# Cross-attention block on eight cores: context values of the last quarters made in the change of layers and in the two units behind it, feed-forward weights split in units 10 to 15, maxima in groups of four

## The chip, the cores and the metric

One Trainium2 chip, eight cores. Every core runs the same program on its own 256 of the 2048 tokens as queries; nothing is exchanged between cores. The metric is the device time in microseconds of the slowest core, the median over runs. TensorE has a clock of two levels, 1.2 and 2.4 GHz; the profile gives the granted clock as a share of full speed.

## What is computed

A transformer block of three parts, each with a layer norm before it and a residual after it. All in float32:

```python
x = _attn(_ln(x, g1, b1), _ln(x, g1, b1), Wq1, Wk1, Wv1, Wo1, bo1) + x   # self: 2048 keys
x = _attn(_ln(x, g2, b2), context, Wq2, Wk2, Wv2, Wo2, bo2) + x          # cross: 1601 keys of width 192
x = _geglu_ff(_ln(x, g3, b3), Wp, bp, Wf, bf) + x                        # 256 -> 2048 -> 1024 -> 256

def _attn(xq, xc, Wq, Wk, Wv, Wo, bo):
    q, k, v = xq @ Wq, xc @ Wk, xc @ Wv        # 16 heads of 64
    scores = jnp.einsum('bnhd,bshd->bhns', q, k) * scale
    out = jnp.einsum('bhns,bshd->bnhd', softmax(scores), v)
    return out @ Wo + bo
```

## The kernel before, in words

**Units and slots.** A unit is a pair of heads in one layer: units 0 to 7 are the self-attention, 8 to 15 the cross-attention. A unit goes through its keys in tiles of 128, 16 tiles in the first layer and 13 in the second; the place of a tile in its unit is called a slot here. In each slot TensorE makes the scores of one tile for both heads (`scores`, L528 and L534), ScalarE takes exp of them (`probs`, L738), GpSimd adds them up over the tiles (`sums`, L501), and every second slot TensorE multiplies the probabilities of the last two tiles with the values (`weighted_values`, L548, into the bank `attn_out`).

**Jobs.** All else that a unit needs is cut in jobs that `unit_jobs` lays in the slots of the unit ahead: for unit T = u + 1 the query projection (q, L627), four key chunks (k, L603, 512 wide in the first layer and 400 in the second), eight pairs of maxima (max, L566: scores of a key chunk against 128 queries, reduced by VectorE at L864), and the transpose of the maxima (row, L631), which SyncE copies into the last row of the query tile (L439) ahead of the unit's first scores. Values are made in quarters of 256 columns (two units each), one value job (v, L616) for two key tiles: 8 jobs in the first layer, 7 in the second, the last of which has one tile. sum and y belong to the unit before: sum of the probabilities and its reciprocal (L645, L932), and the output projection (L653, added at L941).

**Split numbers.** Matmul operands are held as a high and a low part. For keys and queries ScalarE copies the high part from the bank (L775, L780), then VectorE subtracts it from the bank for the low part (L927); only then is the bank free. Weights are split by VectorE alone with `split` (a cast, L849, and a subtraction, L851).

**Order.** `STEPS` lists all jobs once; each engine walks the list in that order and waits on semaphores only. On VectorE the maxima of a step come first, then key jobs of steps before it (`late`), then the rest. Between units 7 and 8 the change of layers stands: sum and y of unit 7, layer norm 2, the queries, maxima and row of unit 8, with the 14 value jobs of quarters 4 and 5 laid between them. The values of quarters 6 and 7 are made in slots 7, 8, 9 and 11 of units 10 to 13.

**Banks.** PSUM has eight banks: two for scores, one for `attn_out`, three that the maxima take in turn, and two for all other jobs (four between units, when the two score banks are used too). A job waits until the job that had its bank last has been taken out of it.

**The end.** The feed-forward weights are loaded in unit 14 (3 MB, over the first value buffer and the context) and split on VectorE in 12 pieces of 128x512, one in each of the slots 0 to 11 of unit 15. After unit 15 come sum, y, layer norm 3, and the feed-forward (L712, L693).

## Time and profile before

| | us |
|---|---|
| median of 3 runs | 607.31 (606.54 to 608.09) |
| time of the profiled execution | 608.31 |
| its span, slowest core (core 5) | 606.2 |
| spans of the eight cores | 602.2 to 606.2 |
| TensorE busy | 560.2 (92%) |
| VectorE busy | 384.1 (63%) |
| ScalarE busy | 291.5 (48%) |
| GpSimd busy | 290.3 (48%) |

A row of a timeline begins with the start in us from the start of the span, then the duration, the engine, the line of the kernel, the instruction, and how often it stands in a row; in brackets is the idle time of the engine before it and what ended it. Matmuls are pipelined: one takes 0.28 us from its start to its end, and the next starts after 0.12, so the time that a group takes on TensorE is read from start to start. Unit boundaries can be found by the copies of `attn_out` (L812), which start at 387.11, 412.15, 441.50, 469.84, 499.19, 527.52 and 549.73 us for units 8 to 14.

### The profile page before, as it was taken

The page shows a single profiled execution, that of the slowest core. Times are in us where ns is not written, and L with a number is a line of the kernel's source. Part 1 is how long each engine was busy: PE and PEld are TensorE (multiplying, and loading weights), DVE is VectorE, ACT ScalarE, POOL GpSimd, SP SyncE. Part 2 cuts the span into 40 slices and gives each one's busy share as a digit, 9 for nine tenths or more (in the row PEclk, how much of TensorE's full clock was granted, in tenths as well). Part 3 has the DMA queues.
Part 4 walks back from the last instruction along what each step waited for, and adds up shares of the span by engine and source line. Part 5 has one row for each costly group of instructions (what it writes and reads, how often), then busy time and mean ns, then how long its engine had stood idle before and what let it go on. Part 6 is the DMA issues. An engine that isn't in the chain of part 4 may idle for free.

```text
span 606.2 us, 9636 instructions; the slowest of 8 cores (602.2 to 606.2 us)
## 1 busy us (share of the span) xinstructions
PE 560.2 (92%) x3550; PEld 410.9 (68%) x3550; DVE 384.1 (63%) x671; ACT 291.5 (48%) x558; POOL 290.3 (48%) x228
## 2 busy tenths in 40 slices
PE   1689999999999999999999889999999999999468
PEld 1558676777767777676677676667776777666357
DVE  5875836658375673838644437587575847588944
ACT  1525546464554645545463444646464555544231
POOL 5420665545455554556681006575554636477300
PEclk9999999999999999999999869999999999999859
DMA  8421202022021311203100203213030302080000
GB/s 226 127 49 53 72 18 69 21 62 52 10 70 28 69 36 35 64 10 87 44 15 2 68 0 73 54 36 90 11 73 9 73 10 56 23 248 11 1 1 18
DMA packets 21052, 31.40 MB, mean 52 GB/s; under 512 B 3085, under 2 KB 13454, under 8 KB 20750
## 3 DMA queue, kind: packets, MB, share of 16 engines
q1 hardware_dynamic: 21006, 30.79, 19.6%
q8 instruction: 29, 0.48, 0.3%
q14 instruction: 17, 0.14, 0.1%
HBM read 15.53 MB, written 0.26 MB: 26 GB/s over the span
## 4 chain that ended last, share of the span: by engine, by line
PE 84%; DVE 8%; ACT 4%; DMA 2%; issue 2%; SPq 0%; DVEq 0%
PE attn_out L548 18%; PE work L603 13%; PE work L616 12%; PE scores L528 12%; PE max_scores L566 9%; PE scores L534 8%; PE work L653 2%; DMA v_sb<-x 2%; PE scores L616 2%; PE work L627 2%; PE max_scores L712 2%; PE work L645 1%; DVE part_max L864 1%; DVE xn_hi L849 1%; DVE xn_lo L851 1%
## 5 line engine op out<-in xcount | busy, mean ns | idle before, releaser
L501 POOL TENSOR_TENSOR sums<-sums,probs 128x512 f32<-128x512 f32 (+1 forms) x194 | 250.4, 1291 | 138.1 <-ACT probs L738 132.3
L738 ACT ACTIVATE probs<-scores 128x512 f32<-128x512 f32 (+1 forms) x232 | 136.5, 598 | 126.6 <-PE scores L534 121.7
L864 DVE TENSOR_REDUCE part_max<-max_scores 128x1 f32<-128x512 f32 (+2 forms) x256 | 149.2, 627 | 59.6 <-PE max_scores L566 57.6
L528 PE MATMUL scores<-q_hi,k_both 128*128 128x256 f32 (+1 forms) x464 | 134.6, 313 | 0.0
L548 PE MATMUL attn_out<-probs,v_sb 128*64 128x256 f32 (+1 forms) x928 | 126.2, 391 | 0.4 <-ACT probs L738 0.3
L534 PE MATMUL scores<-q_lo,k_one 65*128 65x256 f32 (+1 forms) x464 | 120.7, 283 | 0.7 <-DMA q_lo<-max_rows 0.7
L528 PEld LDWEIGHTS scores<-q_hi,k_both 128*128 128x128 f32 (+1 forms) x464 | 87.2, 188 | 48.1 <-issue 29.5
L775 ACT CAST k_both<-work 64x512 fp32r<-64x512 f32 (+2 forms) x122 | 64.9, 532 | 52.3 <-PE work L603 51.4
L534 PEld LDWEIGHTS scores<-q_lo,k_one 65*128 65x128 f32 (+1 forms) x464 | 87.4, 188 | 2.0 <-issue 0.9
L927 DVE TENSOR_TENSOR k_both<-work,k_both 64x512 fp32r<-64x512 f32 (+2 forms) x122 | 76.6, 628 | 19.0 <-ACT k_both L775 16.6
L548 PEld LDWEIGHTS attn_out<-probs,v_sb 128*64 128x64 f32 (+1 forms) x928 | 56.9, 136 | 42.8 <-issue 15.6
L501 POOL TENSOR_TENSOR sums<-probs 128x512 f32<-128x512 f32 x16 | 21.0, 1312 | 117.8 <-ACT probs L738 117.8
L566 PE MATMUL max_scores<-k_both,q_hi 64*128 64x512 f32 (+2 forms) x256 | 65.7, 481 | 6.1 <-ACT k_both L775 3.3
L787 ACT COPY v_sb<-work 128x512 f32<-128x512 f32 (+1 forms) x51 | 29.1, 573 | 55.9 <-PE work L616 55.8
L927 DVE TENSOR_TENSOR q_lo<-work,q_hi 64x256 fp32r<-64x256 f32 x30 | 12.6, 421 | 58.0 <-ACT q_hi L780 57.8
L566 PEld LDWEIGHTS max_scores<-k_both,q_hi 64*128 64x128 f32 x256 | 26.7, 189 | 27.8 <-ACT k_both L775 5.7
L616 PE MATMUL work<-w_v_parts,xn_hi 128*128 128x256 f32 x232 | 42.7, 286 | 0.0
L603 PE MATMUL work<-xn_hi,w_k 128*128 128x512 f32 x116 | 38.6, 414 | 0.0
L932 DVE RECIPROCAL sum_recip<-work 128x256 f32<-128x256 f32 x14 | 24.6, 1758 | 19.0 <-PE work L645 19.0
L616 PEld LDWEIGHTS work<-w_v_parts,xn_hi 128*128 128x128 f32 x232 | 33.6, 189 | 2.2 <-issue 2.2
L603 PE MATMUL work<-ctx_hi,w_k 128*128 128x400 f32 (+1 forms) x64 | 25.6, 400 | 0.0
L603 PEld LDWEIGHTS work<-xn_hi,w_k 128*128 128x128 f32 x116 | 19.7, 189 | 7.9 <-issue 5.3
(136 smaller groups left out, 654.7 us busy)
## 6 DMA issues: line engine op xcount, KB each, us to landing
k_one<-k_both SPq DMA_DIRECT2D x64, 128.0 KB, 2.3
k_one<-k_both SPq DMA_DIRECT2D x48, 100.0 KB, 2.2
w_qk<-wqk SPq DMA_DIRECT2D x16, 256.0 KB, 3.6
v_sb<-x SPq DMA_DIRECT2D x4, 512.0 KB, 9.5
w_v<-wv SPq DMA_DIRECT2D x8, 256.0 KB, 3.9
w_o<-wo SPq DMA_DIRECT2D x16, 128.0 KB, 2.1
v_sb<-wp SPq DMA_DIRECT2D x1, 2048.0 KB, 10.2
k_one<-k_both SPq DMA_DIRECT2D x16, 100.5 KB, 2.3
```

Of the source, the lines that this page charges most:

```text
L501: nc.gpsimd.tensor_tensor(acc, probs[0:rows, (g - 1) % RING, :] if t == 1 else acc, probs[0:rows, g % RING, :], ALU.add).then_inc(sums_add ...
L528: nc.tensor.matmul(dst, k_both[b][a][:, cut], q_hi[b][a][:, :], start=True, stop=False)
L534: last = nc.tensor.matmul(dst, k_one[b][a][:, cut], q_lo[b][:, a, :], start=False, stop=True)
L548: last = nc.tensor.matmul(out_bank[a * HALF:(a + 1) * HALF, 0:QUERIES], v_sb[0:m, Q % 2, t, col:col + HALF], probs[0:m, g % RING, a * QUER ...
L566: nc.tensor.matmul(max_banks[n % 3][:, 0:width], q_hi[T % 2][a][rows, i * P:(i + 1) * P], k_both[T % 2][a][rows, start:start + width], sta ...
L603: last = nc.tensor.matmul(work[:, 0:width], w_k[0:rows, part, :], src[0:rows, start:start + width], start=(n == 0), stop=(n == len(terms) ...
L616: last = nc.tensor.matmul(work[0:m, (t % 2) * QUARTER:(t % 2 + 1) * QUARTER], src[0:rows, t * P:t * P + m], w_v_parts[Q % 2][0:rows, part, :],
L738: nc.scalar.activation(probs[0:m, g % RING, :], score_banks[g % 2][0:m, :], ACT.Exp, scale=SCALE).then_inc(probs_ready, 1)
L775: last = nc.scalar.copy(k_both[T % 2][a][rows, start:start + width], work[rows, 0:width])
L787: nc.scalar.copy(v_sb[0:m, Q % 2, 2 * n:2 * n + tiles, :], work[0:m, 0:tiles * QUARTER].rearrange("p (t n) -> p t n", n=QUARTER)).then_inc ...
L864: nc.vector.tensor_reduce(part_max[:, a * Q_TILES + i, j:j + 1], max_banks[n % 3][:, 0:width], AX.X, ALU.max).then_inc(max_taken, 1)
L927: last = nc.vector.tensor_tensor(lo, work_of(job)[rows, 0:width], hi.bitcast(FP32), ALU.subtract)
```

## The change

**Banks.** The three banks of the maxima and the two work banks become one pool of five (`POOL_BANKS`), given out by least recent use, to maxima and other jobs alike; between units other jobs may take the two score banks as well.

**Maxima.** A max job is now one key chunk with all four of its matmuls and reductions in a row, so a unit has four groups of four in place of eight pairs: slots 3, 5, 7, 9 in the first layer, 2, 4, 6, 8 in the second. The row job of the second layer always stands in slot 10.

**Values.** 20 value jobs lie in the change of layers (quarters 4 and 5, and six of quarter 6), and the last eight in slots 7, 8, 9 and 11 of units 8 and 9; none in units 10 to 13. Quarters 6 and 7 go to a buffer of their own (`v_late`) that lies over the normalised tokens, which are dead after the first layer. The splits of the last two value weights move into the change.

**Feed-forward weights.** They are loaded in three parts of 1 MB into the buffer of the context (units 5, 12 and 14) and split in pieces laid as `FF_SLOTS` says: two each in units 10 to 13, the last four in slots 0, 2, 5 and 6 of unit 15.

**Between units** VectorE no longer defers the key split behind the next maxima.

```diff
+POOL_BANKS = 5
...
     if within:
-        for n, t in enumerate(range(3, 11) if layer == 0 else range(2, 10)):
-            slots[t].append(max_job(T, n))
+        for j, t in enumerate((3, 5, 7, 9) if layer == 0 else (2, 4, 6, 8)):
+            slots[t].append(("max", T, j))
         slots[0].append(("q", T))
-        slots[12 if layer == 0 else 10 if Q is not None else 11].append(("row", T))
+        slots[12 if layer == 0 else 10].append(("row", T))
...
+    if u in (PAIRS, PAIRS + 1):
+        rest = value_rest()
+        half = len(rest) // 2
+        for job, t in zip(rest[half:] if u % 2 else rest[:half], (7, 8, 9, 11)):
+            slots[t].append(job)
...
-    if u == UNITS - 2:
-        slots[2].append(("load_ff",))
-    if T == UNITS:
-        for k in range(FF_PIECES):
-            slots[k].append(("ff", k))
+    if u in FF_LOADS:
+        slots[12 if u == 5 else 0].append(("load_ff", FF_LOADS[u]))
+    if u in FF_SLOTS:
+        for k, t in FF_SLOTS[u]:
+            slots[t].append(("ff", k))
...
+FF_SLOTS = {10: ((0, 1), (1, 7)), 11: ((2, 1), (3, 7)), 12: ((4, 4), (5, 9)), 13: ((6, 1), (7, 7)),
+            15: ((8, 0), (9, 2), (10, 5), (11, 6))}
+FF_LOADS = {5: 0, 12: 1, 14: 2}
+FILLED = 20
...
-            fill = [("v", Q, n) for Q in (4, 5) for n in range(LAYERS[1].value_jobs)]
-            jobs = [("sum", u - 1), *fill[:4], ("y", u - 1), ("stats", 1), ("std", 1), *fill[4:6],
-                    ("norm", 1), *fill[6:8], ("ln", 1), *fill[8:9], ("q", u), *fill[9:10]]
-            for n in range(2 * K_CHUNKS):
-                jobs += [max_job(u, n)] + (fill[10 + n // 3:11 + n // 3] if n % 3 == 2 else [])
-            jobs += [("row", u), *fill[12:]]
+            fill = [("v", Q, n) for Q in (4, 5, 6, 7) for n in range(LAYERS[1].value_jobs)]
+            jobs = [("sum", u - 1), *fill[:2], ("y", u - 1), ("stats", 1), ("std", 1), *fill[2:5],
+                    ("norm", 1), ("ln", 1), *fill[5:7], ("wv", 6), ("load_wv", 7), ("q", u), *fill[7:9]]
+            for j in range(K_CHUNKS):
+                jobs += [("max", u, j), *fill[9 + 2 * j:11 + 2 * j]]
+                if j == 2:
+                    jobs += [("wv", 7)]
+            jobs += [("row", u), *fill[17:FILLED]]
...
+    def take(self, job, banks, place):
+
+        bank = self.bank[job] = min(banks, key=lambda b: self.latest[b])
+        self.used[bank] += 1
+        self.latest[bank] = place
+        self.uses[job] = self.used[bank]
...
-        max_banks = [psum(f"max_scores{n}") for n in range(3)]
         out_bank = psum("attn_out")
-        work_banks = [psum(f"work{n}") for n in range(2)] + score_banks
-        ff_banks = max_banks + [out_bank]
+        work_banks = [psum(f"work{n}") for n in range(POOL_BANKS)] + score_banks
+        ff_banks = work_banks[:3] + [out_bank]
...
-                    if job[0] == "k":
+                    if job[0] == "k" and step.tile is not None:
                         late.append(job)
```

How the order of instructions moves is shown at three places. The first is VectorE at the start of unit 10. k_both is a key split, part_max a maximum, w_v_parts the split of value weights, w_p0 that of the first half of the feed-forward weights; the number behind work is the bank. Before:

```order
L849 CAST w_v_parts0<-w_v 128x512
L851 TENSOR_TENSOR w_v_parts0<-w_v,w_v_parts0 128x512
L927 TENSOR_TENSOR k_both10<-work0,k_both10 64x400
L927 TENSOR_TENSOR k_both11<-work0,k_both11 64x400
L864 TENSOR_REDUCE part_max<-max_scores2 128x1
L864 TENSOR_REDUCE part_max<-max_scores0 128x1
L864 TENSOR_REDUCE part_max<-max_scores1 128x1
L864 TENSOR_REDUCE part_max<-max_scores2 128x1
L927 TENSOR_TENSOR k_both10<-work1,k_both10 64x400
L927 TENSOR_TENSOR k_both11<-work1,k_both11 64x400
```

After:

```order
L960 TENSOR_TENSOR k_both10<-work4,k_both10 64x400
L960 TENSOR_TENSOR k_both11<-work4,k_both11 64x400
L882 CAST w_p0<-ctx_stage 128x512
L884 TENSOR_TENSOR w_p0<-ctx_stage,w_p0 128x512
L897 TENSOR_REDUCE part_max<-work0 128x1
L897 TENSOR_REDUCE part_max<-work1 128x1
L897 TENSOR_REDUCE part_max<-work2 128x1
L897 TENSOR_REDUCE part_max<-work3 128x1
L960 TENSOR_TENSOR k_both10<-work4,k_both10 64x400
L960 TENSOR_TENSOR k_both11<-work4,k_both11 64x400
```

The split of value weights ahead of the first key split is gone, a piece of the feed-forward weights stands between the first key split and the first maxima, and the four maxima ahead of the next key split, which were the pairs of slots 2 and 3, are all of slot 2.

The second is TensorE in unit 10. max_scores (before) and the maxima (after) are those of unit 11; the last row of each piece begins the fourth key chunk. Before (slots 4 and 5):

```order
L566 MATMUL max_scores0<-k_both10,q_hi10 128x400
L566 MATMUL max_scores1<-k_both11,q_hi11 128x400
L548 MATMUL attn_out<-probs,v_sb 64x256 x4
L528 MATMUL scores1<-q_hi00,k_both00 128x256
L534 MATMUL scores1<-q_lo0,k_one00 128x256
L528 MATMUL scores1<-q_hi01,k_both01 128x256
L534 MATMUL scores1<-q_lo0,k_one01 128x256
L566 MATMUL max_scores2<-k_both10,q_hi10 128x400
L566 MATMUL max_scores0<-k_both11,q_hi11 128x400
L603 MATMUL work1<-ctx_hi,w_k 128x402
```

After (slots 4 and 5):

```order
L600 MATMUL work1<-k_both10,q_hi10 128x400
L600 MATMUL work2<-k_both11,q_hi11 128x400
L600 MATMUL work3<-k_both10,q_hi10 128x400
L600 MATMUL work4<-k_both11,q_hi11 128x400
L583 MATMUL attn_out<-probs,v_sb 64x256 x4
L563 MATMUL scores1<-q_hi00,k_both00 128x256
L569 MATMUL scores1<-q_lo0,k_one00 128x256
L563 MATMUL scores1<-q_hi01,k_both01 128x256
L569 MATMUL scores1<-q_lo0,k_one01 128x256
L637 MATMUL work0<-ctx_hi,w_k 128x402
```

Before, the fourth key chunk goes to work1, the bank of the second, and the third is in work0. After, it goes to work0, and work0 is the bank of the third key chunk (slot 3); the maxima between the two hold work1 to work4. On VectorE the four reductions of slot 4 stand ahead of the split that frees work0.

The third is VectorE at the end of unit 15, up to the sum of unit 15 (the last reciprocal). Before:

```order
L851 TENSOR_TENSOR xn_lo<-v_sb,xn_hi 128x512
L849 CAST xn_hi<-v_sb 128x512
L851 TENSOR_TENSOR xn_lo<-v_sb,xn_hi 128x512
L849 CAST w_f_hi<-ctx_stage 128x512
L851 TENSOR_TENSOR w_f_lo<-ctx_stage,w_f_hi 128x512
L849 CAST w_f_hi<-ctx_stage 128x512
L851 TENSOR_TENSOR w_f_lo<-ctx_stage,w_f_hi 128x512
L849 CAST w_f_hi<-ctx_stage 128x512
L851 TENSOR_TENSOR w_f_lo<-ctx_stage,w_f_hi 128x512
L849 CAST w_f_hi<-ctx_stage 128x512
L851 TENSOR_TENSOR w_f_lo<-ctx_stage,w_f_hi 128x512
L932 RECIPROCAL sum_recip<-scores0 128x256
```

After:

```order
L882 CAST w_f_hi<-ctx_stage 128x512
L884 TENSOR_TENSOR w_f_lo<-ctx_stage,w_f_hi 128x512
L965 RECIPROCAL sum_recip<-work3 128x256
L968 TENSOR_TENSOR o_norm<-o_raw,sum_recip 128x256
L882 CAST w_f_hi<-ctx_stage 128x512
L884 TENSOR_TENSOR w_f_lo<-ctx_stage,w_f_hi 128x512
L974 TENSOR_TENSOR x_own<-x_own,work4 128x512
L882 CAST w_f_hi<-ctx_stage 128x512
L884 TENSOR_TENSOR w_f_lo<-ctx_stage,w_f_hi 128x512
L882 CAST w_f_hi<-ctx_stage 128x512
L884 TENSOR_TENSOR w_f_lo<-ctx_stage,w_f_hi 128x512
L965 RECIPROCAL sum_recip<-scores1 128x256
```

Before, twelve pieces stand in the unit, the last eight of them without anything between; after, four pieces with the sum and y of unit 14 among them.

## Rows read from the trace of the kernel before

**Rows 1.** First line of the page: span of the slowest core

```profile
span 606.2 us, 9636 instructions; the slowest of 8 cores (602.2 to 606.2 us)
```

**Rows 2.** Busy time by stretch: change of layers, units 9, 10, 11, tail

```profile
core 5: us, PE busy (x) PEld busy (x) DVE busy (x) ACT busy (x) POOL busy (x), PEclk, DMA share, GB/s
...
324.40:361.00 36.60, 33.40 (x188) 27.93 (x185) 14.43 (x30) 14.59 (x28) 0.00 (x0) 0.77 0.11 29
...
387.00:412.00 25.00, 24.75 (x155) 16.91 (x153) 18.31 (x32) 13.29 (x28) 15.39 (x12) 1.00 0.20 49
...
412.00:441.50 29.50, 29.41 (x195) 21.49 (x194) 19.64 (x35) 15.61 (x32) 15.36 (x12) 1.00 0.20 52
...
441.50:469.80 28.30, 27.72 (x179) 19.68 (x178) 18.48 (x33) 14.80 (x30) 15.40 (x12) 1.00 0.18 44
...
565.40:583.00 17.60, 4.97 (x25) 2.90 (x21) 12.66 (x25) 3.20 (x6) 0.17 (x1) 0.68 0.00 0
```

**Rows 3.** Timeline of TensorE, ahead of unit 0: start, duration, instruction, idle before

```profile
36.72 0.50 PE L566 MATMUL max_scores<-k_both,q_hi 64*128 64x512 f32 x2 [1.26 <-ACT k_both L775]
```

**Rows 4.** Chain of waits, change of layers: start, us, what

```profile
326.12 1.37 PE scores L616 x10
327.49 2.37 PE work L616 x20
```

**Rows 5.** Timeline of TensorE, change of layers to first score of unit 9

```profile
341.93 1.66 PE L566 MATMUL max_scores<-k_both,q_hi 64*128 64x400 f32 x3 [0.87 <-DVE part_max L864]
...
354.44 0.37 PE L631 MATMUL scores<-ident,query_max 128*4 128x128 f32 x1 [1.05 <-DVE query_max L868]
...
357.90 0.41 PE L528 MATMUL scores<-q_hi,k_both 128*128 128x256 f32 x1
...
363.04 0.45 PE L566 MATMUL max_scores<-k_both,q_hi 64*128 64x400 f32 x2 [0.79 <-ACT k_both L775]
...
383.07 0.36 PE L534 MATMUL scores<-q_lo,k_one 65*128 65x256 f32 x1 [0.68 <-DMA q_lo<-max_rows]
```

**Rows 6.** Timeline of TensorE in unit 9, slots 5 to 10

```profile
394.79 0.45 PE L603 MATMUL work<-ctx_hi,w_k 128*128 128x402 f32 x1
...
395.81 0.28 PE L528 MATMUL scores<-q_hi,k_both 128*128 128x256 f32 x1
...
396.76 1.08 PE L548 MATMUL attn_out<-probs,v_sb 128*64 128x256 f32 x8
...
397.77 0.39 PE L528 MATMUL scores<-q_hi,k_both 128*128 128x256 f32 x1
...
398.45 0.45 PE L566 MATMUL max_scores<-k_both,q_hi 64*128 64x400 f32 x2
...
398.82 0.39 PE L528 MATMUL scores<-q_hi,k_both 128*128 128x256 f32 x1
...
402.89 0.65 PE L645 MATMUL work<-sums,ones 128*64 128x256 f32 x4
```

**Rows 7.** Timeline of VectorE in unit 9

```profile
387.12 1.16 DVE L927 TENSOR_TENSOR k_both<-work,k_both 64x400 fp32r<-64x400 f32 x2 [0.16 <-ACT k_both L775]
...
399.15 2.02 DVE L864 TENSOR_REDUCE part_max<-max_scores 128x1 f32<-128x400 f32 x4
```

**Rows 8.** Timeline of ScalarE in unit 9

```profile
391.96 0.99 ACT L775 CAST k_both<-work 64x400 fp32r<-64x400 f32 x2 [0.89 <-PE work L603]
```

**Rows 9.** Timeline of TensorE, end of unit 15 and after

```profile
566.51 0.60 PE L645 MATMUL scores<-sums,ones 128*64 128x256 f32 x4
...
575.34 2.04 PE L653 MATMUL scores<-w_o,o_norm 128*128 128x256 f32 x4 [8.23 <-DVE o_norm L935]
```

**Rows 10.** Timeline of VectorE, unit 15 and after

```profile
558.13 1.51 DVE L849 CAST xn_hi<-v_sb 128x512 fp32r<-128x512 f32 x1
...
559.67 1.65 DVE L851 TENSOR_TENSOR xn_lo<-v_sb,xn_hi 128x512 fp32r<-128x512 f32 x1
...
572.87 1.75 DVE L932 RECIPROCAL sum_recip<-scores 128x256 f32<-128x256 f32 x1
```

More of the change, by code:

```diff
@@ L122, in unit_jobs @@
         half = len(jobs) - len(jobs) // 2
-        for job, t in zip(jobs[half:] if u % 2 else jobs[:half], (9, 11, 13, 15) if layer == 0 else (7, 8, 9, 11)):
+        for job, t in zip(jobs[half:] if u % 2 else jobs[:half], (9, 11, 13, 15)):
+            slots[t].append(job)
[3 more added lines that the diff above has]
+        for job, t in zip(rest[half:] if u % 2 else rest[:half], (7, 8, 9, 11)):
             slots[t].append(job)
@@ L175, in schedule, with max_parts @@
     return steps
+def max_parts(job):
+    return [("max", job[1], job[2], i, a) for i in range(Q_TILES) for a in range(2)]
 WORK = ("turn", "ctx", "k", "q", "v", "row", "sum", "y", "ln")
@@ L186, in __init__ @@
         self.number, self.bank, self.uses, self.split, self.max_number = {}, {}, {}, {}, {}
[L187 to L189 removed]
+        self.value_last = {}
+        self.used = [0] * (POOL_BANKS + 2)
+        self.latest = list(range(-POOL_BANKS - 2, 0))
+        place = 0
         for step in steps:
[L191 removed]
+            banks = range(POOL_BANKS + 2) if step.tile is None else range(POOL_BANKS)
             for job in step.jobs:
                 if job[0] == "max":
[L194 removed]
+                    self.max_number[job] = len(self.max_number)
+                    for part in max_parts(job):
+                        place += 1
+                        self.take(part, range(POOL_BANKS), place)
                 if job[0] in WORK:
[L196 to L201 removed]
+                    self.number[job] = len(self.number)
+                    place += 1
+                    self.take(job, banks, place)
                 if job[0] in SPLIT:
@@ L205, in __init__ @@
                     self.value_last[job[1]] = job
-    def last(self, bank, n):
-        return max((m for job, m in self.number.items() if m < n and self.bank.get(job) == bank), default=-1)
+    def take(self, job, banks, place):
[3 more added lines that the diff above has]
+        self.uses[job] = self.used[bank]
     def uses_before(self, bank, tile, steps):
@@ L697, in down @@
                         last.then_inc(down_ready, 1)
[L699 to L701 removed]
+            for bank in range(POOL_BANKS + 2):
+                pe.wait_ge(work_taken[bank], COUNTS.used[bank])
             for f in range(FF_TILES):
```

132 lines of the change are left out of this document (65 added, 67 removed).

## Prediction

> **What bounds the kernel now.** Read first the span and the stretches by unit. The slowest core spans 606.2 us [rows 1]; the profiled execution took 608.31, 1.0 over the median of the three runs (607.31), so the sum is made against 608.31 and its difference laid on the median. In units 9 to 11 TensorE is busy for 24.75 of 25.0, 29.41 of 29.5 and 27.72 of 28.3 us, VectorE for some 18 to 20 [rows 2]: TensorE sets the units. A unit grows by what TensorE gets: unit 10 has four value jobs (8 key tiles) and takes 4.4 us more than unit 9. Three places are not full: the start, where TensorE waits twice for 1.26 us for the copy of a key chunk [rows 3]; the change of layers, with a granted clock of 0.77 [rows 2] and maxima that wait for their reductions [rows 5]; and the end, where TensorE stands 8.23 us [rows 9] because VectorE is behind with weight pieces: the sum of unit 15 is made at about 567.1, its reciprocal starts at 572.87 [rows 9, 10]. Moving a value job as such gains nothing, since it costs TensorE the same elsewhere; the gain has to come from those three places, and the question is what units 8 to 14 pay.
>
> **Start.** With groups of four, both waits of 1.26 us [rows 3] (the second, at 42.13, is like it) get a value job or two between the key chunk and its maxima. That is 2.5 us. Switching between the full array and the half array of the maxima costs too: in slot 7 scores and two maxima take 1.05 us (397.77 to 398.82), of which the two maxima are 0.37 and four matmuls at 0.12 are 0.48, so a group costs 0.2 in switches [rows 6]. Three groups fewer: 0.6. Start: -3.1.
>
> **First layer.** Maxima of even slots stand ahead of the values there, which need a switch anyway, so nothing is saved. A key chunk now goes to the bank of the chunk before it; by durations like those below it is free some 0.4 us ahead of need (4.65 us between the groups, against 5.2 for maxima, copy and split, with 0.95 of head start). Taken as 0; if wrong by 0.5 a chunk, +3.5 over seven units.
>
> **Change of layers.** Before, first value job to first score of unit 8 is 326.12 to 357.90, 31.8 us [rows 4, 5], with 26 key tiles in it. At full clock four tiles take 2.37 us [rows 4], 0.593 each, 15.4 in all; 16.4 us are maxima at VectorE's pace, waits (0.87, 1.05 among them) and half clock. After, 38 tiles take 22.5, sixteen maxima at 0.185 plus four groups of switches 3.8, and projection, transposes and row about 2.0 (estimate, from their matmuls at 0.12). Each group of maxima has two value jobs (2.4 us) behind it, longer than its reductions (2.02, [rows 7]), so nothing waits but short pieces: 28.5. Unit 8 begins 3.3 us earlier and 12 tiles are done: -3.3. The granted clock fell here after TensorE had waited between maxima; it should now stay at 1.00.
>
> **Units 8 to 14 without weight pieces.** Four groups fewer, each outside the even slots, save 0.8 per unit. Against it stand new waits. Take unit 9's durations: a key chunk 1.02 (394.79 to 395.81), values of two tiles 1.01 (396.76 to 397.77), scores 0.58, two maxima 0.37 [rows 6]; a key split 1.16, four reductions 2.02 [rows 7]; the copy of the high part 0.99 [rows 8]. From the first maximum of slot 4, TensorE is through with maxima (0.74), values (1.01) and the scores of slot 5 (0.58) after 2.3 us and wants the bank of the third key chunk. VectorE needs 0.5 until the first result, 2.02 for the reductions, then 1.16 for the split that frees it: 3.7, and 0.1 to signal. Wait: 1.45. The same in slots 6 to 8: 1.45 where a value job asks for the bank in slot 7, 0.9 where the maxima of slot 8 do. And 0.4 in slot 2, where the second key chunk follows the first maxima and the split of the first ends at 388.28 [rows 7]. Unit 9: 7 tiles at 0.55 (4.4 us by 8) +3.9, -0.8, waits +3.3: +6.4. Unit 8: the same, less 0.9 of waiting for the row's transfer (0.68 idle and its issue), which was late because the row stood a slot later [rows 5]; plus 0.2: +5.7. The copy that its first maxima wait for (0.79, [rows 5]) stays. Unit 14: waits 2.8, -0.8, -0.3 for a bank: +1.7.
>
> **Units 10 to 13** lose 4 or 3 value jobs and get two pieces each. What a piece costs is seen in unit 15: beside GpSimd's additions cast and subtraction take up to 1.51 and 1.65 us [rows 10], alone 1.06 (six pieces from 566.50 to 572.87). GpSimd is busy with additions for 15.4 us of a unit, 1.28 each [rows 2]. A piece in slot 1 falls on two additions in a row: 3.2; elsewhere 2.2. Here the Trainium skill, SBUF — State Buffer, section "SBUF: two separate sides", says that VectorE and GpSimd hold a shared port pair for a whole instruction and that the other then blocks fully; by that a piece behind two additions would take 1.06 + 2 x 1.28 = 3.6, 0.4 more, and the sum would be 1 us higher.
> VectorE in unit 10, from the unit's first scores: first key split done at 5.3, piece 8.5, maxima 10.5, second split 11.7 (TensorE wants that bank for the last maximum of slot 4 at 11.2), maxima 13.8, third split 15.0 (TensorE wants it at 13.6: wait 1.5), maxima of slot 6 until 19.1, fourth split 20.3 (wait 0.95), piece 22.5, maxima of slot 8 and the last reduction 24.75. TensorE wants the row at 23.25: wait 1.6. Its sum of unit 9 then stands at 24.95, where unit 9 had its own at 402.89 [rows 6], 19.9 after its first scores: unit 10 takes 25.0 + 5.05 = 30.1, against 29.4 before. Unit 11 has its second piece in slot 3, ahead of the maxima of slot 4: the wait for the third key bank becomes 3.4, the row waits no more: 30.4, against 28.3. Unit 12 has its pieces in slots 4 and 9, behind the split that is waited for: 25.0 + 1.9 of waits net + 1.0 for a later reciprocal = 27.9, against 29.4. Unit 13 as 10: 30.1, against 28.3. Together 118.5 against 115.4: +3.1. Bounds: pieces of 1.06 make it -5, pieces of 3.2 everywhere +6.
> The loads of 1 MB stand in SyncE's queue ahead of key copies; unit 12's must land within some 9 us, before slot 4. Taken as 0; late, it holds VectorE there by its lateness.
>
> **End.** Four pieces in unit 15, the last in slot 6: VectorE is free, and the reciprocal starts with the sum, at about 567.2 in place of 572.87: -5.7. The output projection then comes before the clock has fallen (2.04 us at half clock, [rows 9]; 1.1 at full): -0.9. Unit 15 itself: -0.3. The feed-forward begins at half clock as before (granted 0.68 in that stretch, [rows 2]); how soon the clock rises moves it by up to 1.7 either way.
>
> **Sum.** -3.1 - 3.3 + 5.7 + 6.4 + 3.1 + 1.7 - 0.3 - 6.6 = +3.6. So 611.9 for an execution like the profiled one, 610.9 on the median of the runs: 0.6% slower. Two changes within 0.3% (1.8 us) of 607.3 can't be told apart by such measurements; this is outside.
>
> **Rivals.** *Faster: the pieces fit in VectorE's gaps.* In unit 9 VectorE is idle for 6.7 of 25 us [rows 2]. If pieces cost 1.06 to 1.5, and splits come sooner since TensorE's own waits move the maxima apart, units 10 to 13 take about 27, 7.5 us less than my walk: 603.5. For it: GpSimd rests for 40% of a unit. Against it: the idle time lies behind the last maximum, the pieces ahead of it. It decides from a piece of 2 us down. Chance 0.27.
> *Same: waits at the key banks are shorter by 0.3 us each.* Some twenty of them: -6 at most, -3 as taken: 607.5. Chance 0.2.
> *Slower: the clock falls in the units.* In the change of layers it fell after TensorE had run maxima at VectorE's pace with idle times up to 0.87 us between them, and was low for long enough to bring that stretch to 0.77 [rows 2, 5]; unit 11 now has a wait of 3.4 and each unit two of 1 to 1.5. One fall costs about what it cost there, 2 to 4 us of matmuls at 0.21 in place of 0.12, three falls some 8: 619. Here the Trainium skill, TensorE: Matmul & The Clock Gate, "A second HAM failure mode: psum-queue depth-cycling", says that short waits on banks between groups of matmuls are enough to make the clock swing; by it every unit from 8 to 14 would show a clock below 1.00. Against it: in unit 8 TensorE waited 0.79 us at full clock without a fall. Chance 0.15.
> My own forecast has 0.38.
>
> **Chances and range.** Faster 0.27, same 0.2, slower 0.53 (my forecast, the fall of the clock). Range 602 to 618: the bounds of the pieces and of the banks' waits below, the clock above; my case alone is 607 to 615.
>
> **What would show it.** Start: no idle of 1.26 before L600. Change: first score of unit 8 at about 351.5 from the start of the span, clock 1.00 there. Units: TensorE idle before L637 with VectorE's split (L960) as releaser, about 1.4 us each, and before L665 in units 10 and 13; unit 9 about 31.4 us. End: idle ahead of L687 down from 8.2 to about 2.6. I am wrong if TensorE is over 98% busy in units 8 to 14, or if pieces (L882, L884) take under 1.5 us in units 10 to 13.

## The result, and the profile after

The changed kernel took 613.98 us (median of six runs, 611.22 to 669.09), the kernel before 607.57 in the same session (six runs, 606.54 to 608.44). The ratio is 1.0085, 95% interval 1.0054 to 1.0116: slower by 0.85%, some 5.2 us. (Two runs of the changed kernel, 626.05 and 669.09, had cores of one die at a lower clock and are left out of the ratio.) The forecast was 610.9, 0.6% slower. The profiled execution took 611.22, its slowest core, 7, spans 609.2 us:

```profile
span 609.2 us, 9645 instructions; the slowest of 8 cores (604.3 to 609.2 us)
PE 539.7 (89%) x3550; PEld 400.8 (66%) x3550; DVE 385.1 (63%) x671; ACT 291.1 (48%) x558; POOL 291.4 (48%) x228
PEclk9999999999999999999999989999898999999959
```

Against [rows 1] the span is 3.0 longer. Where these 3.0 come from is seen by cutting both spans at ScalarE's copies of the attention output (one at each unit's end). This is the view of busy time by stretch, core 7, for units 6, 8 with the change of layers, 9 to 14 and the end; the columns are as in [rows 2]:

```profile
261.30:292.60 31.30, 29.11 (x176) 19.46 (x175) 25.19 (x36) 14.40 (x27) 19.25 (x15) 0.95 0.26 63
315.33:381.63 66.30, 60.91 (x436) 50.49 (x432) 31.81 (x65) 34.98 (x68) 15.28 (x12) 0.97 0.16 39
381.63:412.64 31.01, 27.66 (x189) 20.44 (x188) 18.03 (x32) 15.37 (x32) 15.34 (x12) 1.00 0.16 40
412.64:444.18 31.54, 25.53 (x154) 17.55 (x153) 22.79 (x36) 13.35 (x27) 15.41 (x12) 0.95 0.16 40
444.18:475.77 31.59, 25.62 (x154) 17.25 (x153) 22.78 (x36) 13.24 (x28) 15.41 (x12) 0.95 0.16 39
475.77:503.20 27.43, 23.55 (x154) 16.31 (x153) 22.36 (x36) 13.13 (x28) 15.81 (x12) 1.00 0.31 83
503.20:533.79 30.59, 24.23 (x154) 16.52 (x153) 23.65 (x36) 13.23 (x27) 15.48 (x12) 1.00 0.13 32
533.79:557.93 24.14, 20.77 (x138) 13.88 (x138) 17.33 (x30) 10.68 (x21) 15.29 (x12) 1.00 0.32 84
573.63:609.20 35.57, 24.63 (x168) 22.26 (x164) 16.51 (x38) 8.98 (x16) 0.00 (x0) 0.80 0.03 8
```

TensorE had been busy for 24.75 of 25.0 us in unit 9 [rows 2] and is now busy for 27.66 of 31.01; in units 10, 11 and 13, where it lost all its value jobs, it is busy for 24 to 26 of 31. The work went and idle time took its place. Part by part, slowest core before against slowest core after:

| part | before | after | difference | forecast |
|---|---|---|---|---|
| start and unit 0 | 92.3 | 86.0 | -6.3 | -3.1 |
| units 1 to 5 | 179.7 | 175.3 | -4.4 | 0 |
| unit 6 | 29.7 | 31.3 | +1.6 | 0 |
| unit 7 | 22.7 | 22.7 | 0 | 0 |
| change of layers, unit 8 | 62.7 | 66.3 | +3.6 | +2.4 |
| unit 9 | 25.0 | 31.0 | +6.0 | +6.4 |
| units 10 to 13 | 115.4 | 121.2 | +5.8 | +3.1 |
| unit 14 | 22.2 | 24.1 | +1.9 | +1.7 |
| unit 15 | 15.7 | 15.7 | 0 | -0.3 |
| end | 40.8 | 35.6 | -5.2 | -6.6 |

The differences add up to +3.0. Some of the slowest core's numbers are its own. By the median of all cores the start gains 5.4, and units 10 and 11 take 31.5 and 30.6 us, units 12 and 13 27.4 and 30.6.

The waits behind this, in TensorE's timeline, core 7. First unit 9, then unit 10:

```profile
382.85 0.45 PE L637 MATMUL work<-ctx_hi,w_k 128*128 128x400 f32 x1 [0.51 <-DVE k_both L960]
390.79 0.45 PE L637 MATMUL work<-ctx_hi,w_k 128*128 128x402 f32 x1 [1.42 <-DVE k_both L960]
396.13 0.38 PE L650 MATMUL work<-w_v_parts,ctx_hi 128*128 128x256 f32 x1 [1.42 <-DVE k_both L960]
...
417.57 0.45 PE L637 MATMUL work<-ctx_hi,w_k 128*128 128x400 f32 x1 [0.84 <-DVE part_max L897]
420.20 0.44 PE L600 MATMUL work<-k_both,q_hi 64*128 64x400 f32 x1 [0.41 <-DVE k_both L960]
423.44 0.45 PE L637 MATMUL work<-ctx_hi,w_k 128*128 128x402 f32 x1 [1.10 <-DVE k_both L960]
428.87 0.63 PE L600 MATMUL work<-k_both,q_hi 64*128 64x402 f32 x4 [1.04 <-DVE k_both L960]
433.77 0.27 PE L665 MATMUL work<-ident,query_max 128*4 128x128 f32 x1 [2.09 <-DVE query_max L901]
```

In unit 9 the releaser is VectorE's split of a key chunk, whose bank the next chunk (or value job) gets. Unit 10 has a wait ahead of nearly every group and of the row (the first, 0.52 us at 413.86, is like unit 9's first and not shown). Beside it, VectorE's own timeline of unit 10, behind its first key split:

```profile
413.83 1.39 DVE L882 CAST w_p<-ctx_stage 128x512 fp32r<-128x512 f32 x1
415.26 1.65 DVE L884 TENSOR_TENSOR w_p<-ctx_stage,w_p 128x512 fp32r<-128x512 f32 x1
416.94 2.02 DVE L897 TENSOR_REDUCE part_max<-work 128x1 f32<-128x400 f32 x4
418.99 1.16 DVE L960 TENSOR_TENSOR k_both<-work,k_both 64x400 fp32r<-64x400 f32 x2
420.18 2.02 DVE L897 TENSOR_REDUCE part_max<-work 128x1 f32<-128x400 f32 x4
422.23 1.16 DVE L960 TENSOR_TENSOR k_both<-work,k_both 64x400 fp32r<-64x400 f32 x2
```

No row has an idle time in brackets: the first piece (3.1 us beside GpSimd's additions) has put VectorE behind, and the first maxima, which TensorE began at 412.71, are reduced from 416.94 on.

### The profile page after: what moved, and what is told of

Its sections match the earlier page's. It is cut to its first block, busy times and chain, and to the rows that moved or that the text cites. A ratio compares the mean times of both kernels' runs of the same rounds, so it can differ in the third digit from the quotient of the medians.

```text
span 609.2 us, 9645 instructions; the slowest of 8 cores (604.3 to 609.2 us)
## 1 busy us (share of the span) xinstructions
PE 539.7 (89%) x3550; PEld 400.8 (66%) x3550; DVE 385.1 (63%) x671; ACT 291.1 (48%) x558; POOL 291.4 (48%) x228
## 4 chain that ended last, share of the span: by engine, by line
PE 70%; DVE 19%; ACT 5%; issue 3%; DMA 1%; SPq 0%; DVEq 0%; ACTq 0%
PE attn_out L583 14%; PE work L650 10%; PE work L637 10%; PE scores L563 10%; DVE part_max L897 7%; PE scores L569 7%; DVE k_both L960 5%; PE work L600 5%; ACT q_hi L813 3%; PE work L687 2%; PE scores L650 2%; PE work L661 2%; PE work L745 2%; DMA v_sb<-x 1%; PE work L679 1%
## 5 line engine op out<-in xcount | busy, mean ns | idle before, releaser
L897 DVE TENSOR_REDUCE part_max<-work 128x1 f32<-128x512 f32 (+2 forms) x256 | 144.1, 625 | 29.9 <-PE work L600 28.5
L583 PE MATMUL attn_out<-probs,v_sb 128*64 128x256 f32 (+1 forms) x720 | 101.1, 401 | 0.4 <-ACT probs L771 0.3
L960 DVE TENSOR_TENSOR k_both<-work,k_both 64x512 fp32r<-64x512 f32 (+2 forms) x124 | 78.0, 629 | 32.0 <-ACT k_both L808 30.5
L583 PEld LDWEIGHTS attn_out<-probs,v_sb 128*64 128x64 f32 (+1 forms) x720 | 45.2, 138 | 32.2 <-issue 7.5
L600 PE MATMUL work<-k_both,q_hi 64*128 64x512 f32 (+2 forms) x256 | 45.5, 423 | 8.1 <-DVE k_both L960 6.4
L637 PE MATMUL work<-xn_hi,w_k 128*128 128x512 f32 x120 | 40.1, 415 | 0.9 <-DVE k_both L960 0.5
L650 PE MATMUL work<-w_v_parts,xn_hi 128*128 128x256 f32 x224 | 40.8, 285 | 0.0
L820 ACT COPY v_sb<-work 128x512 f32<-128x512 f32 (+1 forms) x36 | 20.8, 580 | 30.8 <-PE work L650 30.7
L650 PEld LDWEIGHTS work<-w_v_parts,xn_hi 128*128 128x128 f32 x224 | 32.5, 189 | 2.3 <-DVE k_both L960 2.2
L600 PEld LDWEIGHTS work<-k_both,q_hi 64*128 64x128 f32 x256 | 20.3, 186 | 18.6 <-issue 6.4
L583 PE MATMUL attn_out<-probs,v_late 128*64 128x256 f32 (+1 forms) x208 | 28.3, 391 | 0.0
```

What stands on the lines that cost most here:

```text
L583: last = nc.tensor.matmul(out_bank[a * HALF:(a + 1) * HALF, 0:QUERIES], values_of(Q)[0:m, t, col:col + HALF], probs[0:m, g % RING, a * QUE ...
L600: nc.tensor.matmul(work_of(part)[:, 0:width], q_hi[T % 2][a][rows, i * P:(i + 1) * P], k_both[T % 2][a][rows, start:start + width], start= ...
L637: last = nc.tensor.matmul(work[:, 0:width], w_k[0:rows, part, :], src[0:rows, start:start + width], start=(n == 0), stop=(n == len(terms) ...
L650: last = nc.tensor.matmul(work[0:m, (t % 2) * QUARTER:(t % 2 + 1) * QUARTER], src[0:rows, t * P:t * P + m], w_v_parts[Q % 2][0:rows, part, :],
L897: nc.vector.tensor_reduce(part_max[:, a * Q_TILES + i, j:j + 1], work_of(part)[:, 0:width], AX.X, ALU.max).then_inc(taken(part), 1)
L960: last = nc.vector.tensor_tensor(lo, work_of(job)[rows, 0:width], hi.bitcast(FP32), ALU.subtract)
```

## The experiments

In the short diffs the line taken out has a minus. All ratios are against the kernel before, run on the same chip. Kernels s1 to s4 and s6 to s10 start from the changed kernel, b1 and b2 from the kernel before.

**s1: the key split ahead of the reductions.**

```diff
+                if maxima or step.tile is not None:
+                    for job in late:
+                        job_part(job)
+                    late = []
                 for job in maxima:
                     job_part(job)
-                if maxima or step.tile is not None:
-                    for job in late:
-                        job_part(job)
-                    late = []
```

> The changed kernel with one thing turned round: in a step that has both, VectorE splits the waiting key chunk ahead of the four reductions of the maxima, no longer behind them. Theory 1 (order on VectorE): the waits of 1.42 us for the bank of the third key chunk's split (slots 5 and 7) exist only because four reductions, 2.02 us, stand ahead of the split. They go: units 8, 9, 12 and 14 lose 2.4 to 2.8 us each (unit 9: 31.0 to about 28.2), units 10, 11 and 13, where a weight piece keeps VectorE behind anyway, at most 1 each: about 602. Rival A (amount of work): VectorE has the same work up to the last maximum, the wait only moves to the maxima and to the row's transposition: 612 to 614. Rival B (clock): the units' waits are long because TensorE's clock falls; turning the order does nothing to units 10, 11 and 13, and the falls there stay (granted clock 0.89 to 0.95 of those units).

Measured: 601.57 us, ratio 0.9882 (0.9850 to 0.9914), some 12 us less than the changed kernel. Busy time by stretch on core 0, units 9 and 10:

```profile
376.87:404.61 27.74, 27.23 (x189) 20.49 (x188) 18.03 (x32) 15.36 (x31) 15.39 (x12) 1.00 0.18 44
404.61:434.69 30.08, 25.71 (x154) 17.84 (x153) 22.54 (x36) 13.34 (x27) 15.43 (x12) 0.94 0.17 42
```

Unit 9 went from 31.0 to 27.7: both waits of 1.42 are gone (the one of 0.51 ahead of the second key chunk stays), with the same work in the unit, so they came from the order on VectorE. Unit 10, with its pieces, still takes 30.1 (31.5 before this edit): there the wait moved to the row:

```profile
424.29 0.27 PE L665 MATMUL work<-ident,query_max 128*4 128x128 f32 x1 [2.58 <-DVE query_max L901]
```

So rival A holds in the units with pieces, and theory 1 in the others.

**s2: the pieces behind the maxima.**

```diff
-FF_SLOTS = {10: ((0, 1), (1, 7)), 11: ((2, 1), (3, 7)), 12: ((4, 4), (5, 9)), 13: ((6, 1), (7, 7)),
+FF_SLOTS = {10: ((0, 11), (1, 12)), 11: ((2, 11), (3, 12)), 12: ((4, 11), (5, 12)), 13: ((6, 11), (7, 12)),
```

> The changed kernel with the eight weight pieces of units 10 to 13 in the last two slots (11 and 12) of each unit, behind the maxima, the row and the reciprocal, in place of slots 1, 3, 4, 7 and 9. Theory 1 (a piece ahead of the maxima delays everything that TensorE waits for): units 10, 11 and 13 go from 30.6 to 31.5 us to what unit 12 takes, whose pieces stand later (27.4), or 27.1, which is unit 9's 31.0 less its seven tiles of values (3.9); 10 us in all, about 604. Rival A (pieces cost VectorE up to 3.2 us wherever they stand, and the split of the next unit's query chunk then comes late): 2 us less per unit at most, about 609. Rival B (the clock): without waits on the row the granted clock stays at 1.00 in units 10, 11 and 13; if it still falls, the falls are not the pieces' doing.

Measured: 597.90 us, ratio 0.9831 (0.9800 to 0.9862), some 15 us less than the changed kernel. Units 10 to 13 take 26.9 to 27.0 us on most cores, at a granted clock of 1.00 (four cores fell once each in one of units 11 to 13, to 0.94, and took up to 28.3 there). Unit 9, untouched, keeps 31.0. Theory 1 put the gain 6 us too low. A unit's two pieces cost less here, too: 1.50 + 0.69 and 0.42 + 0.69 us (core 0), in place of 1.39 + 1.65 and 0.93 + 1.65 (core 7 of the changed kernel).

**s3: both edits.**

> Both edits: the key split ahead of the reductions, and the weight pieces in slots 11 and 12 of units 10 to 13. Theory 1: the two waits are separate and their gains add; units 10 to 13 are then bound by TensorE alone, about 24.8 us each (unit 9 before the change, which had no value jobs either, took 25.0), units 8 and 9 lose 2.8 each and unit 14 2.4: 586 to 590, well below both kernels. Rival A (amount of work on VectorE, 22 to 24 us a unit with two pieces): units 10 to 13 stay at 27: about 598. Rival B (the clock falls in any unit with waits): each remaining fall costs 1 to 2 us.

Measured: 580.16 us, ratio 0.9542 (0.9518 to 0.9566). Core 2, units 9 and 10:

```profile
378.72:406.44 27.72, 27.20 (x189) 20.48 (x188) 18.04 (x32) 15.35 (x31) 15.40 (x12) 1.00 0.19 44
406.44:431.12 24.68, 23.70 (x154) 16.57 (x153) 21.00 (x36) 13.10 (x27) 15.37 (x12) 1.00 0.21 51
```

Each of units 10 to 13 takes 24.7 us on all eight cores, with the clock at 1.00: no fall is left there (none in units 9 and 14 either). The gain (33 us against the changed kernel) is more than the sum of both alone (28), as each edit alone leaves units 10, 11 and 13 the other's waits. It is better than expected by 6 us.

**s4: the second layer's maxima in pairs.** In place of `("max", T, j)` in slots 2, 4, 6 and 8, `("max", T, n // 2, n % 2)` in slots 2 to 9.

> The changed kernel with the maxima of the second layer in pairs again (two a slot in slots 2 to 9), in the same pool of five banks; first layer, start, change of layers, values and pieces as changed. Theory 1 (a group of four holds VectorE for 2.02 us ahead of a key split): with pairs the third key bank comes 1.0 us sooner, the waits in slots 5 and 7 fall from 1.42 to about 0.8 and 0.3, and four more switches of TensorE's form cost 0.8 a unit: net -0.5 to -1 a unit, about 608. Rival A (the pool of shared banks is at fault, not the fours): the waits stay, and the switches are added: 618.

Measured: 609.27 us, ratio 1.0021 (1.0000 to 1.0042): 4 us less than the changed kernel, where 6 were expected. Unit 9 went to 29.8 (31.0 in fours), units 10 and 11 to 30.4 and 30.5. Rival A fails: the waits of unit 9 (core 2) shrank to 0.44 and 0.27. So fours cost 1.2 us on balance in unit 9, and the order on VectorE more (3.3, s1). Two waits for a key split are left in pairs, where the kernel before had none in this unit; whether the common pool of banks makes them was not tested by itself.

**s6: the first layer's maxima in pairs,** on top of s3.

> The kernel of s3_both with the maxima of the first layer's units in pairs again (slots 3 to 10); start, second layer and pieces as in s3_both. Theory 1: each group of maxima costs TensorE about 0.2 us in changes of form wherever it stands, also in even slots ahead of the values; the units 0 to 5 go from 35.3 to 36.2 us as in the kernel before the change, about 5.5 in all: 585.5. Rival (the first layer gained from the order of the banks or from where reductions stand): the time stays at 580.

Measured: 583.13 us, ratio 0.9585 (0.9569 to 0.9600), 2.6 us more than s3. Units 1 to 5 take 36.0, 36.0, 36.0, 35.3 and 35.2 against 35.3, 35.5, 35.3, 34.8 and 34.4: 3.3 us together. Against it unit 6 takes 29.65 on every core, where s3 has 31.3 on most. Twenty more groups cost 3.3 us, 0.17 each, where the expectation had 5.5 in all. Neither difference was in the forecast: the gain of the fours, and what they do to unit 6.

**s7: the split of the key weights later in the first layer,** on top of s3.

```diff
-        slots[10].append(("wk", u + 2))
+        slots[13 if layer == 0 else 10].append(("wk", u + 2))
```

> The kernel of s3_both with the split of the next key weights moved from slot 10 to slot 13 in the first layer, behind the reciprocal of the sum and no longer ahead of it. Theory 1: in unit 6 the two instructions of that split, 0.85 and 1.44 us beside GpSimd's additions, hold up the reciprocal, TensorE waits 2.05 us for its result ahead of the output projection and its clock then falls (31.3 us at 0.95 of full clock; 29.8 where it did not fall). The wait goes, no core falls there: 29.7 us, 1.5 less and up to 3.6 less on a core that fell twice: about 578.5. Rival A: something else makes the clock fall in unit 6 (no value jobs in it, reductions of four in slot 9): nothing changes.

Measured: 579.39 us, ratio 0.9526 (0.9501 to 0.9550), not told from s3 by the time alone, but by the trace: unit 6 takes 28.4 us at clock 1.00 on all eight cores. In the changed kernel, VectorE and TensorE in unit 6 (core 7):

```profile
281.53 0.85 DVE L882 CAST w_k<-w_qk 128x256 fp32r<-128x256 f32 x1
282.42 1.44 DVE L884 TENSOR_TENSOR w_k<-w_qk,w_k 128x256 fp32r<-128x256 f32 x1
283.78 1.75 DVE L965 RECIPROCAL sum_recip<-work 128x256 f32<-128x256 f32 x1
...
286.71 1.10 PE L687 MATMUL work<-w_o,o_norm 128*128 128x256 f32 x4 [2.05 <-issue]
```

In s7 (core 2) the reciprocal starts as soon as TensorE has the sum, and the weights come behind it:

```profile
281.65 1.76 DVE L965 RECIPROCAL sum_recip<-work 128x256 f32<-128x256 f32 x1 [1.07 <-PE work L679]
283.44 0.73 DVE L968 TENSOR_TENSOR o_norm<-o_raw,sum_recip 128x256 f32<-128x256 f32 x1
284.10 1.35 DVE L882 CAST w_k<-w_qk 128x256 fp32r<-128x256 f32 x1
...
284.28 1.10 PE L687 MATMUL work<-w_o,o_norm 128*128 128x256 f32 x4 [0.66 <-issue]
```

The wait of 2.05 us is put down to "issue" in the page's words, but moving VectorE's work took 1.4 of it away: it was the reciprocal. Unit 7 gave 1.1 back (23.8 against 22.7): there the product behind the reciprocal (L968) took 1.52 us in place of 0.43, and the projection waited 1.42 in place of 0.33.

**s8: the value jobs where they were,** on top of s3: `FILLED = 14`, no value jobs in units 8 and 9, the seventh and eighth quarter in units 10 to 13.

> The kernel of s3_both with the value jobs of the second layer where they were before the change: 14 in the change of layers, none in units 8 and 9, four in units 10 and 12, three in units 11 and 13. Theory 1: a value job costs TensorE the same anywhere (seven jobs, 3.9 us less in units 8 and 9 together with the change, as much more in units 10 to 13), but in the change of layers the last two groups of maxima now have one value job and none behind them, so that TensorE waits for reductions of 2.02 us and for the row, and its clock falls: 3 to 4 us slower, about 583.5. Rival A: the move of value jobs was worth nothing: 580. Rival B: units 10 to 13 with value jobs and pieces exceed what VectorE leaves: 586 or more, with waits there.

Measured: 584.96 us, ratio 0.9612 (0.9594 to 0.9629): 4.2 us slower than s3. By the median of the cores the change with units 8 and 9 takes 9.5 us less (81.5 for 91.0), units 10 to 13 take 12.0 more (110.8 for 98.8): 2.5 us together. The rest is in the slowest core's start and units 6 and 7, which the edit does not touch. The 2.5 come from new waits in the change of layers, core 0:

```profile
343.60 0.37 PE L665 MATMUL scores<-ident,query_max 128*4 128x128 f32 x1 [3.46 <-DVE query_max L901]
346.11 0.55 PE L569 MATMUL scores<-q_lo,k_one 65*128 65x256 f32 x1 [1.62 <-DMA q_lo<-max_rows]
```

In s3 (core 0) the row waits 0.33 us there and nothing waits for its transfer; against it the wait for ScalarE in unit 8 falls from 1.70 to 0.16. That fits theory 1: a value job costs TensorE the same elsewhere, but in the change it also covers reductions and the row's transfer.

**b1 and b2: the end alone.** In both, four of unit 15's twelve pieces stand in unit 14 of the kernel before: in slots 9 to 12 (b1), in slots 11 and 12 (b2). The wait for the load stays ahead of the first piece; that for unit 15's first scores now stands ahead of the ninth. The diff is that of b1, without these waits:

```diff
+    if u == UNITS - 2:
+        for k in range(4):
+            slots[9 + k].append(("ff", k))
     if T == UNITS:
-        for k in range(FF_PIECES):
-            slots[k].append(("ff", k))
+        for k in range(4, FF_PIECES):
+            slots[k - 4].append(("ff", k))
```

> The kernel before the change with one thing changed: four of the twelve weight pieces stand in slots 9 to 12 of unit 14, the other eight in slots 0 to 7 of unit 15. Theory 1 (the end waited for VectorE's pieces alone): the reciprocal of unit 15 starts with its sum, the idle time of 8.23 us ahead of the output projection falls to 2.5, and the projection runs before the clock has fallen: 5 to 6 us faster than before, about 602. Rival A: four pieces beside GpSimd's additions hold up unit 14's end or unit 15's start: 2 to 3 us of it are given back. Rival B: the end's gain in the changed kernel (35.6 us after unit 15's last copy, against 40.8) came from the clock: less than 2 us.

> The kernel before the change with the same four weight pieces taken out of unit 15 as in b1_four_pieces, but in slots 11 and 12 of unit 14 (two in each), behind the reciprocal of the sum. In b1_four_pieces the first piece, in slot 9, waited for its load, and the reciprocal stood behind it: unit 14 grew from 22.2 to 27 us or more, while the end shrank from 40.8 to 34 to 36 us. Theory 1 (the end's gain is real and stands by itself): unit 14 stays within 1 us of 22.2 and the end keeps its gain: 5 to 6 us faster than before the change, about 602. Rival: the pieces then fall into the end of unit 14 and hold up the addition of the output and unit 15's reciprocal in slot 1, and 2 to 4 us of it are given back: 605.

Measured: b1 609.43 us, ratio 1.0014 (0.9994 to 1.0034); b2 610.93, ratio 1.0056 (1.0040 to 1.0072). Neither is faster; both expectations missed. The end did shrink, from 40.7 us to between 33.9 and 36.0. In b1 unit 14 grew from 22.2 to between 25.1 and 29.0, and unit 15 to some 17.9 on three cores: the first piece waited 0.8 to 2.0 us for its load on seven cores, with the reciprocal behind it, and the output projection waited 3.2 to 4.3 us on all. In b2 unit 14 kept its 22.2, but unit 15 grew from 15.7 to between 23.5 and 24.0. Core 5 of b2, VectorE and TensorE in unit 15:

```profile
551.73 0.69 DVE L854 TENSOR_TENSOR xn_lo<-v_sb,xn_hi 128x512 fp32r<-128x512 f32 x1
552.34 1.75 DVE L935 RECIPROCAL sum_recip<-work 128x256 f32<-128x256 f32 x1
...
554.65 2.04 PE L656 MATMUL work<-w_o,o_norm 128*128 128x256 f32 x4 [6.66 <-issue]
571.62 2.04 PE L656 MATMUL scores<-w_o,o_norm 128*128 128x256 f32 x4 [2.52 <-DVE o_norm L938]
```

The wait at the end fell from 8.23 to 2.52 as the theory says, and a wait of 6.66 stands ahead of the same projection one unit earlier: five pieces now stand ahead of unit 14's reciprocal, which starts 7.2 us after its sum is made. A queue of pieces in front of one reciprocal was moved in front of the reciprocal before. The pieces must go to places with nothing urgent behind them; neither of the two placements tried in unit 14 is one.

**s9 and s10: the remaining bank wait.** On top of s3; s10 has one of unit 8's value jobs in slot 1 as well.

```diff
-        slots[10].append(("wk", u + 2))
+        slots[13 if u == PAIRS - 2 else 10].append(("wk", u + 2))
-        for j, t in enumerate((1, 3, 5, 7) if layer == 0 else (0, 2, 3, 5)):
+        for j, t in enumerate((1, 3, 5, 7) if layer == 0 else (0, 1, 3, 5)):
```

> The kernel of s3_both with the late split of the key weights in unit 6 alone (slot 13; unit 7 keeps slot 10), and in the second layer the second key chunk made in slot 1 instead of slot 2, ahead of the first maxima. Theory 1: the wait of 0.51 us in slot 2 of eight units is for the split of the first key chunk, whose bank the second one gets; made in slot 1 the second chunk gets the bank of an older split, and the maxima that follow need the first chunk's bank 1.0 us later, when it is free: 4 us less, and half of the wait of 1.7 us in unit 8 is filled. Unit 6 loses 1.5 and unit 7 keeps its 22.7: about 574. Rival: two key chunks in a row put VectorE's first reductions 1.2 us later, and the bank of the third chunk or the last maxima take over the wait: 578.

> The kernel of s9_key_early with one of unit 8's four value jobs in slot 1 instead of slot 7. Theory: in slot 2 of unit 8 TensorE waits for ScalarE's copies of the first key chunk, which stand behind a table load of 1.28 us and the four copies of the query chunk; a value job fills what the key chunk left of that wait (0.7 us) and the clock doesn't fall there: 1 to 2 us less on the cores where it fell: 572.5. Rival: the value's own copy on ScalarE stands ahead of the exponentials and moves the wait on: no difference.

Measured: s9 572.22 us, ratio 0.9397 (0.9353 to 0.9441); s10 574.12, ratio 0.9430 (0.9398 to 0.9463). In s9 units 10 to 13 take 24.1, unit 9 27.1 and unit 6 28.4 us, and unit 7 keeps 22.7. Of the seven waits of 0.51 us for the first key split in units 8 to 14 one is left, of 0.54 in unit 8. It beats the kernel before by 6.0%. s10 is no better: of the wait for ScalarE's copy 0.3 us is left where s9 has 0.9, but its value job takes a bank, and the maxima wait 0.70 and 1.04 us for key splits. Its rival was near: the wait moved on, though not in ScalarE.

## Why the prediction was right, and where it was not

The sign and the size came out: +3.6 us forecast, +2.9 in the profiled executions, +5.2 (3.3 to 7.0) by the ratio. Its steps fared differently, and the agreement owes much to luck: in the table, the start, units 1 to 5 and unit 9 came out 8.0 us below their forecasts in all, the other parts 7.4 above.

**Right.** *Unit 9*: 31.4 forecast, 31.0 measured, with waits of 0.4, 1.45 and 1.45 forecast and 0.51, 1.42 and 1.42 measured; s1 shows their cause by taking it away. *The change of layers by itself*: 28.5 us from the first value job to the first score of unit 8, measured 28.3 (316.94 to 345.26). *Unit 14*: +1.7 and +1.9. *The idle time at the end*: from 8.23 [rows 9] to 2.52.

**Start: -3.1 forecast, -6.3.** The missing 3.2 us are mostly matmuls at half clock and the first wait. TensorE's timeline of the start, changed kernel:

```profile
30.02 1.22 PE L600 MATMUL work<-k_both,q_hi 64*128 64x512 f32 x4
31.18 1.06 PE L637 MATMUL scores<-xn_hi,w_k 128*128 128x512 f32 x2
32.08 0.63 PE L637 MATMUL scores<-xn_lo,w_k 128*128 128x512 f32 x2
...
38.20 0.73 PE L600 MATMUL work<-k_both,q_hi 64*128 64x512 f32 x4
```

The first maxima and the key chunk end at 33.0, 3.0 us after they began. In the kernel before the same work began at 30.24 and ended at 35.5, 5.2 us, with two groups and a wait of 0.36 in it and the whole key chunk at the durations of half clock (1.05 us for two of its matmuls, 0.63 later); 2.2 of the 3.2 that the forecast leaves over are here. The cores tell order and clock apart: cores 2 and 6 of the kernel before ran this chunk at 0.63 already and took 24.0 us from the first maximum to the first score of unit 0, the slowest, 5, took 25.8, and the changed kernel's core 7 takes 19.9. So some 4.1 us are the order (3.1 forecast; the wait of 0.36, 0.56 on cores 2 and 6, was not in it) and 1.8 the clock. Why the matmuls came to full speed sooner was not tested.

**First layer: 0 forecast, -4.4 in units 1 to 5.** The step that failed is the sentence that maxima in even slots need a change of form anyway. The values behind them use a form of their own (`128*64` in the rows), and s6 gives 3.3 us for the five units, 0.17 for each group saved, where the forecast has 0.2 elsewhere. The cause of the other 1.1 us stays open.

**Unit 6: 0 forecast, +1.6.** Missed altogether: the forecast walked VectorE's queue in the second layer only. With maxima in fours the split of the next key weights falls beside GpSimd's additions (0.85 + 1.44 us; 0.28 + 0.42 in the kernel before), and the reciprocal behind it is late (s7). The wait of 2.05 us alone cost almost nothing on balance: core 5 of the changed kernel had no fall of the clock there and took 29.8, against 29.7 before; the cores on which the clock fell took 31.3 and more.

**Change of layers with unit 8: +2.4 forecast, +3.6.** Unit 8 from its first score took 29.2 before and 36.4 after, +7.2 for +5.7. Its first maxima wait longer for ScalarE's copy than the 0.79 us that the forecast let stand:

```profile
350.45 0.63 PE L600 MATMUL work<-k_both,q_hi 64*128 64x400 f32 x4 [1.70 <-ACT k_both L808]
```

But they start 5.2 us after the unit's first scores, as they did before (5.1, there with the first scores still at half clock), so the longer wait by itself adds nothing. What the sum lacks is the fall of the clock behind it (0.95 from 345.3 to 381.6): in s1 this part takes 63.3 us on the cores where it fell as here, and 61.8 on core 7, where it did not. The 1.5 us between them are what unit 8 took beyond its forecast.

**Units 10 to 13: +3.1 forecast, +5.8 (+4.7 by the median of the cores).** The mechanism held: the pieces stand ahead of what TensorE waits for. Two details did not. The table's pairs are piece and slot, and in unit 11 the forecast read "3" as the slot; its pieces are in slots 1 and 7, so it behaves as unit 10, and its wait of 3.4 us doesn't exist. And the waits are more and smaller than forecast (beside that of 0.52, five of 0.41 to 2.09 in unit 10, 5.5 us in all, for three that make 4.05). Each piece in slot 1 costs 3.1 us (3.2 forecast), the second 2.6 or 1.1 (2.2 forecast), and unit 12's two take 1.6 and 1.1: the sign "under 1.5 us" did show for some pieces, those that meet no addition. Here are GpSimd's additions beside unit 10's first piece (cast 413.83 to 415.22, subtraction 415.26 to 416.91):

```profile
413.65 1.29 POOL L535 TENSOR_TENSOR sums<-probs 128x512 f32<-128x512 f32 x1 [4.61 <-ACT probs L771]
415.02 1.34 POOL L535 TENSOR_TENSOR sums<-sums,probs 128x512 f32<-128x512 f32 x1
```

The cast ends 0.28 us after the first addition and the subtraction 0.55 after the second, both less than they take alone (0.42 and 0.69). That fits the rule of the Trainium skill (SBUF — State Buffer, "SBUF: two separate sides") that one engine blocks fully while the other holds the shared port pair. The 3.6 us that the prediction made of it are too many, as it charged two whole additions on top of a whole piece, while the first addition had begun 0.18 us ahead of the cast; the trace has 3.1.

**End: -6.6 forecast, -5.2.** The term of 0.9 for a projection at full clock failed on this core: it takes 1.83 us for 2.04. Behind it the feed-forward's first matmul waited 2.28 (1.16 before the change) and a wait of 0.40 that followed is gone; that is the rest. On cores 0, 3, 4 and 6 the projection took 1.21 to 1.29 and the end 34.0 to 34.2, as forecast.

**The rivals.** The clock did fall, as the third rival says: cores fell in units 6, 8, 9, 10, 11 and 13. The Trainium skill, TensorE: Matmul & The Clock Gate, "A second HAM failure mode: psum-queue depth-cycling", holds that such short waits on banks make the clock swing; the traces agree in that no core fell in units 9 to 14 once the waits of over 1 us were gone (s3, where one of 0.51 is left in each), and not in that every unit with them falls (units 12 and 14 stayed at 1.00 on all cores with waits of 1.4 us in them). But a fall can cost nothing where VectorE sets the time: unit 13 took 30.61 us on core 0 at a granted clock of 0.89, and 30.59 on core 7 at 1.00. Unit 10 took 30.6 on core 0 (0.89) and 31.5 on core 7 (0.95): there the place of the fall counts, 0.9 us. In unit 9 a fall cost 0.1 us on core 0 and 1.5 on core 1 (31.1 and 32.5, both at 0.95, against 31.0 without one), in units 6 and 8 some 1.5. The rival's unit price, 2 to 4 us a fall, was too high. The first rival (pieces fit in VectorE's gaps) is true of slots 11 and 12 and false of slots 1 to 7: s2 and s3 show both. Its figure holds a slip: four units of about 27 us are 10.5 less than the walk's 118.5, not 7.5, and would have made 600.4 (by the same step, the second rival's 607.5 should be 607.9). The second rival, waits shorter by 0.3 us each, did not come: 0.51, 1.42 and 1.42 for 0.4, 1.45 and 1.45.

## What to carry to other kernels

Where one engine's work frees a bank that the bottleneck wants next, put that work ahead of anything longer in its queue, and optional work (here weight pieces) behind the last thing that anyone waits for: two such reorderings, of no work at all, were worth 33 us of 614. Moving load off the bottleneck was worth nothing here until the queue of the engine behind it had been put in order, so walk that queue again, slot by slot. When filler work is moved away from one urgent instruction, look for the urgent instruction that it then stands in front of (b1, b2).
